# First terms of the expert sums: ScalarE's products in place of the base

## The edit

VectorE's two running sums both start from ScalarE's products of bank 0 (expert 0 for j = 0, expert 1 for j = 1). The base is read by GpSimd's second sum, in the place of the product of expert 1. The waits follow the operands: VectorE's chain no longer waits for the base, GpSimd's second sum does, and the buffers of the base and of the products are free again when their new readers are done. The function that scales takes a list of halves, whose default is both.

```diff
--- before.py
+++ after.py
@@ -334,7 +334,7 @@
                 else:
                     pool.wait_ge(x2_done, n.times(1, 1))
                 pool.wait_ge(bias_copied[f], n.times(1, 1))
-                await_(pool, chain_done[f], n.times(8))
+                await_(pool, sum_done[f], n.times(2 * RESIDUAL_SUMS))
                 nc.gpsimd.tensor_tensor(base[:, f], (x_in if f == FFN1 else x2)[:, n.slot], bias_sum[:, f],
                                         ALU.add).then_inc(base_done[f], 1)
 
@@ -345,7 +345,8 @@
                 pool.wait_ge(scaled_done[f], n.times(4, 2 * t + 2))
                 nc.gpsimd.tensor_tensor(chain_sum[:, f, t], chain_sum[:, f, t], scaled[:, f, t, 1], ALU.add).then_inc(done, 1)
                 pool.wait_ge(done, n.times(2 * RESIDUAL_SUMS, RESIDUAL_SUMS * t + 1))
-                nc.gpsimd.tensor_tensor(pool_sum[:, f, t], chain_sum[:, f, t, 0], scaled[:, f, t, 0, 1], ALU.add).then_inc(done, 1)
+                pool.wait_ge(base_done[f], n.times(1, 1))
+                nc.gpsimd.tensor_tensor(pool_sum[:, f, t], chain_sum[:, f, t, 0], base[:, f, t], ALU.add).then_inc(done, 1)
                 pool.wait_ge(done, n.times(2 * RESIDUAL_SUMS, RESIDUAL_SUMS * t + 2))
                 if f == FFN1:
                     await_(pool, normed_done[LN2], (n - 1).times(2))
@@ -453,12 +454,16 @@
                 await_(act, base_done[f], n.times(1))
                 nc.scalar.copy(bias_sum[:, f].rearrange("p t n -> p (t n)"), bias_bank[f][:, :]).then_inc(bias_copied[f], 1)
 
-            def scale_step(f, n, t):
+            def scale_step(f, n, t, parts=(0, 1)):
+
 
                 act.wait_ge(gate_ops, gate_round(f, n).times(GATE_OPS, 12))
-
-                await_(act, sum_done[f], (n - 1).times(2 * RESIDUAL_SUMS, RESIDUAL_SUMS * t + 2))
-                for half, b in enumerate((0, 2)):
+                for half in parts:
+                    b = 2 * half
+                    if half == 0:
+                        await_(act, chain_done[f], (n - 1).times(8, 4 * t + 2))
+                    else:
+                        await_(act, sum_done[f], (n - 1).times(2 * RESIDUAL_SUMS, RESIDUAL_SUMS * t + 1))
                     act.wait_ge(bank_full[f], n.times(8, 4 * t + b + 1))
                     for j in range(2):
                         e = 2 * b + j
@@ -659,7 +664,6 @@
                 done = chain_done[f]
                 if b == 1:
                     dve.wait_ge(gate_ops, gate_round(f, n).times(GATE_OPS, 12))
-                    dve.wait_ge(base_done[f], n.times(1, 1))
                     dve.wait_ge(scaled_done[f], n.times(4, 2 * t + 1))
 
                     await_(dve, sum_done[f], (n - 1).times(2 * RESIDUAL_SUMS, RESIDUAL_SUMS * (t + 1)))
@@ -667,7 +671,7 @@
                 for j in range(2):
                     e = 2 * b + j
                     if b == 1:
-                        start = (base[:, f, t], scaled[:, f, t, 0, 0])[j]
+                        start = scaled[:, f, t, 0, j]
                     else:
                         start = chain_sum[:, f, t, j]
                         dve.wait_ge(done, n.times(8, 4 * t + 1 + j))
```

## The program it belongs to

```python
def ffn(x, We, be, Wg, bg):                      # E = 8 experts, K = 2 chosen
    gates = softmax(x @ Wg + bg)
    topk_gates, topk_idx = top_k(gates, 2)
    topk_gates = topk_gates / sum(topk_gates)
    expert_out = einsum('nd,edo->neo', x, We) + be
    return sum(take(expert_out, topk_idx) * topk_gates)

x = x + 0.5 * ffn(layernorm(x), We, be, Wg, bg)
x = x + attention(layernorm(x), ...)             # 16 heads, neighbours s-1, s, s+1
x = x + 0.5 * ffn(layernorm(x), We, be, Wg, bg)
```

## Where the time went without the edit

| | |
|---|---|
| time, median of 3 executions | 1087.7 us (1087.16 to 1088.61) |
| the profiled execution, its time | 1087.54 us |
| the profiled execution, its span | 1085.7 us |
| TensorE matmuls (PE) busy | 1033.5 us, 95% |
| TensorE weight loads (PEld) busy | 850.7 us, 78% |
| VectorE (DVE) busy | 861.3 us, 79% |
| GpSimd (POOL) busy | 716.6 us, 66% |
| ScalarE (ACT) busy | 544.9 us, 50% |
| mean granted clock of TensorE | 0.988 of full speed |

### Its profile

How to read it: one execution, slowest core, us unless ns; L and a number is a source line. 1 busy time by engine, 2 the same in 40 slices (tenths; PEclk the granted TensorE clock), 3 DMA queues, 4 the chain that set the end, 5 groups by cost and what they waited for, 6 DMA issues and landing times.

```text
span 1085.7 us, 17486 instructions
## 1 busy us (share of the span) xinstructions
PE 1033.5 (95%) x5277; PEld 850.7 (78%) x5277; DVE 861.3 (79%) x2405; ACT 544.9 (50%) x1219; POOL 716.6 (66%) x956
## 2 busy tenths in 40 slices
PE   5889899999999999999999999999999999999785
PEld 3677788888888888888888888888888888887663
DVE  3648888888888888888888888888888888888882
ACT  4264455554545555554555555445555554544431
POOL 3366677666668777666777666677777766664453
PEclk9899999999999999999999999999999999999998
DMA  5001000000000000000000000000000000000000
GB/s 169 11 28 37 15 21 20 3 19 21 21 20 21 20 15 7 20 20 21 20 21 20 13 9 20 20 21 20 20 21 1 21 20 20 11 11 10 11 10 20
DMA packets 12613, 23.02 MB, mean 21 GB/s; under 512 B 2244, under 2 KB 5844, under 8 KB 12520
## 3 DMA queue, kind: packets, MB, share of 16 engines
q1 hardware_dynamic: 9240, 13.37, 3.5%
q0 software_dynamic: 3280, 8.53, 2.8%
HBM read 12.46 MB, written 8.39 MB: 19 GB/s over the span
## 4 chain that ended last, share of the span: by engine, by line
PE 87%; DVE 6%; issue 2%; DMA 1%; ACT 1%; SPq 0%; POOL 0%; DVEq 0%; POOLq 0%; ACTq 0%
PE ffn_bank L906 20%; PE ffn_bank L908 20%; PE ffn_bank L907 20%; PE tr_bank L935 5%; PE mix_bank L906 4%; PE mix_bank L908 4%; PE mix_bank L907 4%; PE tr_bank L948 3%; PE mix_bank L980 2%; PE tr_bank L906 1%; PE tr_bank L907 1%; PE tr_bank L908 1%; DMA we_raw<-in_L_ffn_We 1%; PE tr_bank L955 1%; DVE chain_sum L674 1%
## 5 line engine op out<-in xcount | busy, mean ns | idle before, releaser
L906 PE MATMUL ffn_bank<-we_hi,T_hi 128*128 128x512 f32 x1024 | 410.4, 401 | 3.8 <-DVE chain_sum L674 3.0
L908 PE MATMUL ffn_bank<-we_hi,T_lo 128*128 128x512 f32 x1024 | 401.3, 392 | 0.0
L907 PE MATMUL ffn_bank<-we_lo,T_hi 128*128 128x512 f32 x1024 | 400.8, 391 | 0.0
L465 ACT ACTIVATE we_raw<-ffn_bank,gate 128x256 f32<-128x256 f32 x512 | 207.4, 474 | 159.2 <-PE ffn_bank L908 159.0
L346 POOL TENSOR_TENSOR chain_sum<-chain_sum,we_raw 128x512 f32<-128x512 f32 x128 | 166.2, 1299 | 125.0 <-DVE chain_sum L674 124.7
L906 PEld LDWEIGHTS ffn_bank<-we_hi,T_hi 128*128 128x128 f32 x1024 | 193.0, 189 | 44.0 <-DVE chain_sum L674 4.6
L908 PEld LDWEIGHTS ffn_bank<-we_hi,T_lo 128*128 128x128 f32 x1024 | 193.0, 188 | 41.9
L907 PEld LDWEIGHTS ffn_bank<-we_lo,T_hi 128*128 128x128 f32 x1024 | 193.4, 189 | 35.2
L674 DVE SCALAR_TENSOR_TENSOR chain_sum<-ffn_bank,gate,chain_sum 128x256 f32<-128x256 f32 x256 | 111.4, 477 | 36.4 <-PE ffn_bank L908 36.4
L323 POOL TENSOR_TENSOR var_eps<-mean_var,eps 128x2 f32<-128x2 f32 x96 | 29.1, 303 | 151.3 <-DVE mean_var L594 151.3
L423 ACT CAST T_hi<-tr_bank 128x512 fp32r<-128x512 f32 x128 | 72.1, 590 | 106.6 <-PE tr_bank L935 86.3
(11 more groups left out here) (129 smaller groups left out, 1716.3 us busy)
## 6 DMA issues: line engine op xcount, KB each, us to landing
out_x<-y SPq DMA_DIRECT2D x31, 256.0 KB
we_raw<-in_L_ffn_We SPq DMA_DIRECT2D x2, 1024.0 KB, 13.9
x_in<-in_L_attn_x,x_row POOLq DMA_INDIRECT x60
x_in<-in_L_attn_x SPq DMA_DIRECT2D x2, 256.0 KB, 6.5
moved_qk<-qk SPq DMA_DIRECT2D x4, 124.0 KB
w_raw<-in_L_attn_Wq SPq DMA_DIRECT2D x1, 256.0 KB, 3.0
w_raw<-in_L_attn_Wk SPq DMA_DIRECT2D x1, 256.0 KB, 3.3
w_raw<-in_L_attn_Wv SPq DMA_DIRECT2D x1, 256.0 KB, 4.0
```

The costliest lines, as they stand in the source:

```text
L465: last = nc.scalar.activation(scaled[:, f, t, half, j], ffn_bank[b][:, j * D:(j + 1) * D], ACT.Copy, scale=gate[:, 2 * f + t, e:e + 1])
L906: nc.tensor.matmul(dest, hi[:, t, k, :], w_hi_[:, k, c0:c1], start=(first and k == 0), stop=False, skip_group_check=not first)
L907: nc.tensor.matmul(dest, hi[:, t, k, :], w_lo_[:, k, c0:c1], start=False, stop=False, skip_group_check=not first)
L908: last = nc.tensor.matmul(dest, lo[:, t, k, :], w_hi_[:, k, c0:c1], start=False, stop=(k == KB - 1), skip_group_check=not first)
```

## A guess before measuring

The prediction took TensorE to bound the kernel for most of the run. Its terms, -0.2 us for VectorE's removed wait and +0.1 us for GpSimd's added one, summed to -0.1 us: 1087.6 us, range 1086.4 to 1088.8.

## On the chip

New time over old: 0.9976, so close to no change.

The kernel came out faster by a quarter of a per cent: 1085.34 us at the median against 1088.47 us for the kernel before, run beside it; ratio 0.9976, interval 0.9969 to 0.9982. One of the 18 executions of the changed kernel took 1168.99 us at a mean granted clock of 0.848 and is left out of the ratio. The profiled execution took 1084.92 us, with a span of 1083.1 us (before 1087.54 and 1085.7). Lines from 345 on have moved by a few: VectorE's chain (674) is 678 now, ScalarE's products (465) are 470, the second sum (348) is 349, the matmuls 906 to 908 are 910 to 912; in the kernels of the experiments that add lines they stand one or two lower.

The account below looks back on a forecast made before the run.

Parts of the forecast that it names:

- The filled steps bring nothing: From 500 to 860 us TensorE is busy throughout; counts and shapes stay, so this stretch should give nothing back.
- The real wait for the base is worth 0.2 us in the last two steps: Step at 1050 us: chain starts some 0.7 us earlier, TensorE wins about 0.1 us; at most as much in the last.
- A wait that is met costs nothing on VectorE: VectorE's chains: in filled steps the base is ready long before; a gain was counted only where it came late, in the drain.
- The added wait on GpSimd costs at most 0.08 us: Ahead of GpSimd's second sum: wait for its own older result, met when reached; at most 0.08 us on the closing path.

## Looking back

### Why the prediction of no change was wrong

The forecast was 1087.6 us, with a range of 1086.4 to 1088.8, from a sum of -0.1 us (its base, 1087.7 us, was the median of three executions; over 18 it is 1088.47). The kernel took 1085.34 us against 1088.47, ratio 0.9976 (0.9969 to 0.9982), and in a second comparison 1086.09 against 1088.15, ratio 0.9986 (0.9975 to 0.9997). **The main cause is the fifth wait, the one for the base, that VectorE had ahead of each chain of scaled additions, in the draining steps.** With only that wait put back the kernel took 1088.56 us against 1088.27, ratio 1.0001 (0.9991 to 1.001). With a wait that was met long ago in its place, ahead of just the ten chains of the last five steps it took 1087.76 us against 1088.27, ratio 0.9994 (0.9985 to 1.0003); with the same wait ahead of 116 chains everywhere else it took 1085.97 us against 1088.15, ratio 0.9981 (0.9972 to 0.999).

- **The filled steps bring nothing: right.** TensorE is busy for all of the 360 us from 500 to 860 us in both kernels.
- **The real wait for the base is worth 0.2 us in the last two steps: right in the sum, by luck in its parts.** The chain of the step at 1050 us starts after 0.69 us of idle time instead of 1.37, and from 1044 us to the last matmul the time fell by 0.21 us, from 28.12 to 27.91; with a wait that was met long ago in the drain it is 27.93. The forecast counted 0.1 us at one matmul of each step. The next one came 0.11 us earlier too (at 1054.64 us 0.34 us behind its forerunner, 0.23 after the change), and transposes behind them took about half of it back (at 1064.75 us 0.91 us, then 1.05).
- **A wait that is met costs nothing on VectorE: this is the step that failed.** The forecast priced the removed wait only where the base came late. But in the drain VectorE is on the path, as TensorE waits for its T_lo (the low part of the split operand), and at four chains of the drain (986, 992, 1018 and 1039 us) VectorE stands idle until ScalarE's product is there. With five waits the chain starts 0.18 us behind that product, with four 0.08 us, whether the fifth is the one for the base or one that was met long ago; at 992 us the idle time went from 0.63 to 0.54 us. The gap of TensorE near 996 us went from 2.29 to 2.12 us, and the steps from 1003 to 1044 us took 41.04 us instead of 41.24: 0.37 us together. Every kernel with a fifth wait in the drain has the long values, every one without has the short ones. The trace shows a semaphore instruction of 0.05 us behind the one that waits for the product where there are five waits, and none where there are four. The Trainium skill says, on the page "Perfetto Trace Analysis", section "Identifying Dependency Chains", that an instruction that waits on several engines may have separate wait instructions put in front of it; the trace agrees, with that instruction at 992.02 us. Whether the number of waits counts, or only which of them stands last, no run shows.
- **The filling steps have no term in the sum; they gave 0.34 us.** VectorE's statistics at 90 us lost 0.25 us of idle time, and the gap of TensorE near 96 us fell from 1.67 to 1.33 us. It comes and goes with the fifth wait in the steps ahead of the drain (1.64 to 1.69 us with it, 1.32 to 1.34 without). The operation that gains is another than the one with the wait, and the profile gives only "issue" for it: GpSimd's sum, for which it waits, was there from 88.42 us on. Why it began late is open.
- **The added wait on GpSimd costs at most 0.08 us: right, and nothing in fact.** The idle time before the second sum is 10.0 us over 128 in both kernels.
- **The clock was left out of the sum.** The steady gains add up to 0.34 + 0.37 + 0.21 = 0.92 us; the two ratios stand for 2.6 and 1.5 us. What is left goes with stretches in which TensorE was granted 1.2 GHz. In the profiled pair one such stretch from 999 us on, behind the gap of 2.29 us, made 5.03 us of what took 3.48 us at full clock: 1.55 us. In the second comparison the mean clock over the executions was 0.9896 for the changed kernel and 0.9878 for the kernel before; on 1087 us that is, as an estimate, 2 us of full clock, of which a part lies where TensorE has nothing to do. How large the first gain came out was in part luck: in the second profile of the changed kernel the stretch near 999 us is there again, in an execution of 1086.89 us. The Trainium skill, on the page "TensorE: Matmul & The Clock Gate", section "What's actually happening", says that the clock has two states that follow how busy TensorE was, and that the point of change varies from run to run. The traces agree in that the matmuls of 512 columns stand 0.43 us apart in the stretch and 0.23 us outside it, and that the stretch is there in one profile of the changed kernel and not in the other.

What is shown: the steady 0.92 us, by intervals that repeat to a few hundredths, of which 0.71 us go with the fifth wait and 0.21 us with the late base. The medians of whole executions go the same way: 1085.34 to 1086.09 us without a fifth wait in the drain, 1087.25 to 1088.56 us with one, the kernel before included. Single pairs do not all separate: with a met wait ahead of every chain the ratio was 0.9989 (0.9979 to 0.9998), which overlaps with the 0.9986 of the second comparison. What is borne out but not shown: that the waits act on the clock by making its low stretches rarer. The mean clocks of 0.9893 to 0.9896 without the wait in the drain and 0.9878 to 0.9889 with it point that way, but the kernel before alone spreads over 0.0009. With the wait for the base put back the gap was long and the stretch near 999 us absent. How a gap shorter by 0.17 us would act on the clock stays open; the profiles show the granted clock and not why it fell.

### What to carry to other kernels

Price a wait by where it stands, not only by whether it is met. Here a met wait cost VectorE 0.10 us at each start for which VectorE stood idle until something else arrived, and nothing where VectorE was still busy when its waits were met. In this way it reached the kernel's time only in the drain, where VectorE is on the path of a kernel that TensorE bounds elsewhere. Read such a cost as the time from the last release to the start: the idle time that the profile puts down to "issue" held 0.45 us of waiting for ScalarE as well (0.63 us at the chain of 992 us). In a kernel whose TensorE pauses for some 2 us here and there, add a term for the granted clock to the range, since one stretch at the lower level (1.55 us) weighed more than all the steady gains together (0.92 us).

### What the runs showed of the hardware

The stretches at 1.2 GHz come and go between executions of the same program, with the gaps unchanged: in one profile of the changed kernel the granted clock of 994 to 1006 us was 1.00, in the other 0.86, behind gaps of 2.12 and 2.13 us. With the wait for the base put back it was 1.00 there and 0.72 from 116 to 128 us, in the kernel before 0.86 and 0.86. The matmuls of 512 columns stood 0.43 us apart in these stretches and 0.23 us elsewhere.

VectorE, idle for a product of ScalarE, started its chain 0.08 us behind the product's semaphore where the wait for it stood in the last semaphore instruction, and 0.18 us behind it where one more of 0.05 us followed, whose waits were met already.
